# Expert sums by accumulating DMAs and a three-pass low-precision split of some second products in a fused convolution and mixture-of-experts kernel

### What does this kernel compute?

```python
top_w, top_i = jax.lax.top_k(xf @ Wg + bg, 2)
top_w = jax.nn.softmax(top_w, axis=-1)
w_dense = jnp.sum(jax.nn.one_hot(top_i, 8) * top_w[..., None], axis=1)
for e in range(8):
    h = jax.nn.gelu(xf @ W1[e] + b1[e], approximate=False)   # 64 -> 256
    out = out + w_dense[:, e:e + 1] * (h @ W2[e] + b2[e])    # 256 -> 64
```

### Which lines change?

The sum over experts is no longer added by GpSimd in groups 0 to 6: `weigh` of expert 0 writes `acc` itself (now two buffers, by group), and GpSimd issues for each further expert a DMA that adds `wy` to `acc`, after the DMA before it has landed. Group 7 keeps additions by engines. For the pairs (expert of a group) in `SPLIT`, the fp32 second product is replaced by three 16-bit passes: fp16 high half of W2 times the upper 16 bits of h, bf16 low half of W2 times the same, and high W2 times the bf16 low half of h. The upper half of h is a strided view; the low halves are subtracted by VectorE, for the units 10 and 11 (expert 5) of groups 1 to 6 by GpSimd. GpSimd splits W2 once, at the end of turn 0. The hunks left out only rename `acc` and its semaphore counts in the last group.

```diff
@@ -38,6 +38,23 @@
 LATE = 2
 WBUFS = 4
 HALF = GT // 2
+
+SPLIT = {1: (3, 5, 7), 2: (0, 3, 5, 7), 3: (0, 3, 5, 7), 4: (0, 3, 5, 7), 5: (0, 2, 3, 5, 7), 6: (0, 2, 3, 5, 6, 7), 7: (0, 1, 2, 3, 4, 5)}
+POOL_UNITS = {g: (10, 11) for g in range(1, 7)}
+LOW_BUFS = 4
+
+
+def is_split(g, e):
+    return e in SPLIT.get(g, ())
+
+
+def on_pool(g, c):
+    return c in POOL_UNITS.get(g, ())
+
+
+def lows_until(g, c, pool):
+    return sum(1 for i in range(g + 1) for n in range(UNITS if i < g else c + 1)
+               if is_split(i, n // HALVES) and on_pool(i, n) == pool)
 
 
 def build(nc, x, W_in, dt_bias, A_log, D_param, ln_gamma, ln_beta, W_out, Wg, bg, W1, b1, W2, b2, out):
@@ -76,6 +93,8 @@
         b2_c = sb("b2_c", [P, EXPERTS])
         w1_hi = sb("w1_hi", [P, EXPERTS * HIDDEN], F16)
         w1_lo = sb("w1_lo", [P, EXPERTS * HIDDEN], F16)
+        w2_hi = sb("w2_hi", [P, UNITS, C], F16)
+        w2_lo = sb("w2_lo", [P, UNITS, C], BF16)
         wg_hi = sb("wg_hi", [P, 2 * EXPERTS], F16)
         wg_lo = sb("wg_lo", [P, 2 * EXPERTS], F16)
         wc_pad = sb("wc_pad", [C, IMAGES, P])
@@ -156,9 +175,10 @@
         wd = sb("wd", [P, TILES, EXPERTS])
         wdt = sb("wdt", [TILES * EXPERTS, P])
         h32 = [sb(f"h32_{i}", [P, GT]) for i in range(BUFS)]
+        h_lo = [sb(f"h_lo{i}", [P, GT], BF16) for i in range(LOW_BUFS)]
         gb = [sb(f"gb{i}", [P, HALF]) for i in range(EXPERTS)]
         wy = [sb(f"wy{i}", [P, HALF]) for i in range(WBUFS)]
-        acc = sb("acc", [P, HALF])
+        acc = [sb(f"acc{i}", [P, HALF]) for i in range(2)]
         out_s = sb("out_s", [P, TILES, C])
         gates_dram = nc.dram_tensor("gates_dram", [GROUPS, TILES * EXPERTS, P], F32, kind="Internal").ap()
 
@@ -181,8 +201,8 @@
             om_ready x1_ready stats2_ready mdiff2_ready m22_ready msum2_ready mq2_ready veps2_ready
             rstd2_ready xc2_ready xf_ready xs_hi xs_ready xt_psum xt_sbuf logits_psum lg_ready top_ready
             idx_ready gap_ready tanh_ready gates_ready hot_ready hw_ready wd_ready
-            wdt_psum wdt_sbuf gates_stored z_psum h_ready mm2_done wy_ready acc_added
-            flipped out_ready out_done""".split()
+            wdt_psum wdt_sbuf gates_stored z_psum h_ready mm2_done wy_ready acc_added acc_by_dma
+            flipped out_ready out_done w2_high w2_split low_by_dve low_by_pool""".split()
         S = {n: sem(n) for n in names}
         gb_loaded = [sem(f"gb_loaded{e}") for e in range(EXPERTS)]
 
@@ -251,6 +271,7 @@
             return t.bitcast(BF16).rearrange("p (n half) -> p n half", half=2)[:, :, 1]
 
         v_hi = [upper(t[:, :]) for t in v]
+        h_hi = [upper(t[:, :]) for t in h32]
         rg_hi = upper(rg[:, :])
 
         def turns(turn):
@@ -270,21 +291,33 @@
 
             return IMAGES * (g - 1) + b
 
-        def added(g, e):
-
-            return (EXPERTS - 1) * g + e
+        def wait_added(eng, g, e):
+
+            if g < GROUPS - 1:
+                eng.wait_ge(S["acc_by_dma"], 16 * ((EXPERTS - 1) * g + e))
+            elif e > 0:
+                eng.wait_ge(S["acc_added"], e)
 
         def add_expert(eng, g, e):
 
             eng.wait_ge(S["wy_ready"], EXPERTS * g + e + 1)
-            if e == 1:
-                if g > 0:
-                    eng.wait_ge(S["flipped"], g)
-                first = wy[0]
+            if e > 1:
+                wait_added(eng, g, e - 1)
+            elif 0 < g < GROUPS - 1:
+                wait_added(eng, g - 1, EXPERTS - 1)
+            if g < GROUPS - 1:
+                eng.dma_start(acc[g % 2][:, :], wy[e % WBUFS][:, :], accum_op=ALU.add).then_inc(S["acc_by_dma"], 16)
             else:
-                eng.wait_ge(S["acc_added"], added(g, e - 1))
-                first = acc
-            eng.tensor_tensor(acc[:, :], first[:, :], wy[e % WBUFS][:, :], ALU.add).then_inc(S["acc_added"], 1)
+                eng.tensor_tensor(acc[g % 2][:, :], acc[g % 2][:, :], wy[e % WBUFS][:, :],
+                                  ALU.add).then_inc(S["acc_added"], 1)
+
+        def low_of_h(eng, g, c, done):
+
+            e = c // HALVES
+            eng.wait_ge(S["h_ready"], UNITS * g + c + 1)
+            eng.wait_ge(S["mm2_done"], EXPERTS * g + e - LOW_BUFS // HALVES + 1)
+            eng.tensor_tensor(h_lo[c % LOW_BUFS][:, :], h32[c % BUFS][:, :], h_hi[c % BUFS],
+                              ALU.subtract).then_inc(S[done], 1)
 
         N_CONV, N_FFN = 16 * 7, 16 * 4
 
@@ -436,9 +469,29 @@
                 scales(0)
                 scales_in(3)
 
+            def split_w2():
+
+                pool.wait_ge(ffn_loaded, N_FFN)
+                pool.tensor_copy(w2_hi[:, :, :], w2_s[:, :, :]).then_inc(S["w2_high"], 1)
+                pool.wait_ge(S["w2_high"], 1)
+                pool.tensor_tensor(w2_lo[:, :, :], w2_s[:, :, :], w2_hi[:, :, :],
+                                   ALU.subtract).then_inc(S["w2_split"], 1)
+
+            def lows(g, e):
+
+                for c in range(HALVES * e, HALVES * (e + 1)):
+                    if is_split(g, e) and on_pool(g, c):
+                        low_of_h(pool, g, c, "low_by_pool")
+
             def turn(g):
                 a, d = g + 1, g + 4
                 for p in range(EXPERTS):
+                    if p > 0:
+                        lows(g, p - 1)
+                    elif g > 0:
+                        lows(g - 1, EXPERTS - 1)
+                    if p == 7 and g == 0:
+                        split_w2()
                     if p >= 5:
                         add_expert(pool, g, p - 4)
                     if p < 4 and g > 0:
@@ -888,12 +941,32 @@
                     pe.wait_ge(S["wy_ready"], EXPERTS * g + e - 1)
                 else:
                     pe.wait_ge(S["o_copied"], copied(FILL_Y, 0))
-                for c in range(HALVES * e, HALVES * (e + 1)):
+                if not is_split(g, e):
+                    for c in range(HALVES * e, HALVES * (e + 1)):
+                        for k in range(2):
+                            ins = pe.matmul(y_p[e % 2][k * C:(k + 1) * C, :], w2_s[:, c, :],
+                                            h32[c % BUFS][:, k * HALF:(k + 1) * HALF],
+                                            start=(c == HALVES * e), stop=(c == HALVES * e + 1),
+                                            skip_group_check=True)
+                    ins.then_inc(S["mm2_done"], 1)
+                    return
+                pe.wait_ge(S["w2_split"], 1)
+                last = HALVES * (e + 1) - 1
+                for c in range(HALVES * e, last + 1):
+                    for w in (w2_hi, w2_lo):
+                        for k in range(2):
+                            pe.matmul(y_p[e % 2][k * C:(k + 1) * C, :], w[:, c, :],
+                                      h_hi[c % BUFS][:, k * HALF:(k + 1) * HALF],
+                                      start=(c == HALVES * e and w is w2_hi), stop=False, skip_group_check=True)
+                if lows_until(g, last, False) > 0:
+                    pe.wait_ge(S["low_by_dve"], lows_until(g, last, False))
+                if lows_until(g, last, True) > 0:
+                    pe.wait_ge(S["low_by_pool"], lows_until(g, last, True))
+                for c in range(HALVES * e, last + 1):
                     for k in range(2):
-                        ins = pe.matmul(y_p[e % 2][k * C:(k + 1) * C, :], w2_s[:, c, :],
-                                        h32[c % BUFS][:, k * HALF:(k + 1) * HALF],
-                                        start=(c == HALVES * e), stop=(c == HALVES * e + 1),
-                                        skip_group_check=True)
+                        ins = pe.matmul(y_p[e % 2][k * C:(k + 1) * C, :], w2_hi[:, c, :],
+                                        h_lo[c % LOW_BUFS][:, k * HALF:(k + 1) * HALF],
+                                        start=False, stop=(c == last), skip_group_check=True)
                 ins.then_inc(S["mm2_done"], 1)
 
             def logits_of(g):
@@ -920,13 +993,13 @@
 
             def flip_sum(g):
 
-                pe.wait_ge(S["acc_added"], added(g, EXPERTS - 1))
+                wait_added(pe, g, EXPERTS - 1)
                 if g < GROUPS - 2:
                     pe.wait_ge(S["lg_ready"], g + 3)
                 else:
                     pe.wait_ge(S["wdt_sbuf"], GROUPS)
                 for q in range(TILES // 2):
-                    ins = pe.transpose(sum_p[:, q * P:(q + 1) * P], acc[:, q * P:(q + 1) * P], ident[:, :])
+                    ins = pe.transpose(sum_p[:, q * P:(q + 1) * P], acc[g % 2][:, q * P:(q + 1) * P], ident[:, :])
                 ins.then_inc(S["flipped"], 1)
 
             def last_second_product():
...
@@ -1359,15 +1432,24 @@
                 dve.wait_ge(S["hw_ready"], g + 1)
                 dve.tensor_tensor(wd[:, :, :], hw1[:, :, :], hw2[:, :, :], ALU.add).then_inc(S["wd_ready"], 1)
 
+            def lows(g, e):
+
+                for c in range(HALVES * e, HALVES * (e + 1)):
+                    if is_split(g, e) and not on_pool(g, c):
```

(25 more changed lines are left out.)

### What does the profiler show before the change?

One profiled execution on the slowest core, in us unless ns is written; L12 is line 12 of the kernel. 1 busy time (PEld: TensorE's weight loads), 2 busy tenths in 40 slices (PEclk: granted clock), 3 DMA queues, 4 the chain that ended last, 5 costly groups with the idle time before them and its releaser, 6 DMA issues.

```text
span 312.3 us, 6681 instructions
## 1 busy us (share of the span) xinstructions
PE 288.9 (92%) x2307; PEld 127.9 (41%) x2307; DVE 224.9 (72%) x720; ACT 213.5 (68%) x418; POOL 151.4 (48%) x125
## 2 busy tenths in 40 slices
PE   2987978999799999999999999999999999999995
PEld 2876843543243344343444334343434323323232
DVE  4997894799558896989699896787767465922135
ACT  1454597697479776977788777976667676556650
POOL 5242425737650498409970798137802681433061
PEclk9999799999799999999999999999999999999999
DMA  3990001820173127101630146012720173127111
GB/s 86 212 189 8 3 0 34 192 52 0 29 176 73 36 61 181 35 2 49 164 98 3 38 118 128 28 35 48 164 65 16 42 172 79 35 60 181 37 34 34
DMA packets 48065, 23.38 MB, mean 75 GB/s; under 512 B 6928, under 2 KB 47520, under 8 KB 48032
## 3 DMA queue, kind: packets, MB, share of 16 engines
q1 hardware_dynamic: 47152, 22.92, 30.9%
q10 hardware_dynamic: 880, 0.05, 0.2%
HBM read 20.59 MB, written 2.36 MB: 73 GB/s over the span
## 4 chain that ended last, share of the span: by engine, by line
PE 58%; DVE 8%; ACT 7%; issue 6%; POOL 2%; DVEq 0%; ACTq 0%; POOLq 0%
PE bank L893 28%; PE bank L879 20%; ACT h L609 4%; PE bank L848 2%; ACT L539 2%; PE bank L782 2%; DVE hw L1357 1%; DVE wd L1360 1%; PE bank L808 1%; PE bank L864 1%; PE bank L908 1%; PE bank L816 1%; ACT L543 1%; PE bank L929 1%; POOL rstd L408 1%
## 5 line engine op out<-in xcount | busy, mean ns | idle before, releaser
L609 ACT ACTIVATE h<-bank,b_c 128x1024 f32<-128x1024 f32 x128 | 136.2, 1113 | 40.3 <-PE bank L879 39.5
L893 PE MATMUL bank<-h,w_s 128*64 128x512 f32 x504 | 123.3, 611 | 0.0
L1370 DVE SCALAR_TENSOR_TENSOR wy<-bank,b_c,gb 128x512 f32<-128x512 f32 x63 | 46.8, 746 | 48.3 <-PE bank L893 48.2
L879 PE MATMUL bank<-xt,w_hi 64*128 64x512 f16 x512 | 76.9, 379 | 1.0 <-ACT h L609 0.7
L287 POOL TENSOR_TENSOR acc<-acc,wy 128x512 f32<-128x512 f32 x46 | 65.2, 1417 | 14.6 <-DVE wy L1370 12.0
L893 PEld LDWEIGHTS bank<-h,w_s 128*64 128x64 f32 x504 | 30.9, 137 | 52.4 <-issue 50.3
L287 POOL TENSOR_TENSOR acc<-wy 128x512 f32<-128x512 f32 x8 | 10.1, 1268 | 84.5 <-PE bank L929 83.0
L879 PE MATMUL bank<-xt,w_lo 64*128 64x512 f16 x256 | 48.6, 376 | 0.0
L879 PEld LDWEIGHTS bank<-xt,w_hi 64*128 64x128 f16 x512 | 19.4, 94 | 42.2 <-ACT h L609 18.7
L1097 DVE BATCH_NORM_STATS2 st<-x 128x6 f32<-128x64 f32 x128 | 17.7, 212 | 16.9 <-POOL x L424 13.2
L387 POOL TENSOR_TENSOR rstd<-veps,neg_half 128x8 f32<-128x8 f32 x8 | 14.2, 1773 | 23.1 <-DVE veps L1111 22.0
(11 more groups left out here) (138 smaller groups left out, 420.2 us busy)
## 6 DMA issues: line engine op xcount, KB each, us to landing
gb<-gates_dram SPq DMA_DIRECT2D x128, 128.0 KB, 4.8
out_dram<-out_s SPq DMA_DIRECT2D x7, 256.0 KB, 2.3
w<-in_L_ffn_W_dram SPq DMA_DIRECT2D x2, 512.0 KB, 6.0
x<-in_x_dram SPq DMA_DIRECT2D x2, 256.0 KB, 3.1
x<-in_x_dram SPq DMA_DIRECT2D x1, 512.0 KB, 3.9
w_s<-in_L_ffn_W_dram SPq DMA_DIRECT2D x1, 512.0 KB, 7.8
gates_dram<-wdt SPq DMA_DIRECT2D x8, 32.0 KB, 1.8
out_dram<-out_s SPq DMA_DIRECT2D x2, 128.0 KB, 1.8
```

What stands on the lines that cost most here:

```text
L609: act.activation(h32[c % BUFS][:, :], z_p[c % 2][:, :], ACT.Gelu, bias=b1_c[:, c:c + 1], scale=1.0 / WSCALE).then_inc(S["h_ready"], 1)
L879: ins = pe.matmul(z_p[c % 2][:, k * HALF:(k + 1) * HALF], w[rows, c * P:(c + 1) * P], xt[g % 2][rows, part * HALF:(part + 1) * HALF], star ...
L893: ins = pe.matmul(y_p[e % 2][k * C:(k + 1) * C, :], w2_s[:, c, :], h32[c % BUFS][:, k * HALF:(k + 1) * HALF], start=(c == HALVES * e), sto ...
L1370: dve.scalar_tensor_tensor(out=wy[e % WBUFS][:, :], in0=y_p[e % 2], scalar=b2_c[:, e:e + 1], in1=gb[e][:, :], op0=ALU.add, op1=ALU.mult).t ...
```

### What were the times without the change?

| | |
|---|---|
| median of 3 runs | 315.15 us (314.41 to 315.63) |
| profiled execution: its time / span | 314.11 / 312.3 us |
| busy, share of the span: PE, DVE, ACT, POOL | 92%, 72%, 68%, 48% |
| PE, second products (L893): records, mean | 504, 611 ns |
| PE, first products with w_hi (L879): records, mean | 512, 379 ns |
| chain that ended last: second products, first products, gelu | 28%, 20%, 4% |
| gate load of 128 KB, issue to landing | 4.8 us |
| output store of 256 KB, issue to landing | 2.3 us |
| DMA engines busy, 130 to 165 us | 27% |

### What was predicted before the run?

TensorE was taken to set the time in mid-kernel. 315.2 - 3.2 (turns 1 to 4) - 7.3 (turns 5 to 7) + 1.9 (sums as transfers) = 306.6 us; predicted 306.5 us, range 301 to 314.

### Faster or slower?

The kernel now needs 7.1% more time.

The changed kernel takes 338.4 us in the median (335.9 to 340.9) against 315.2 us: a ratio of 1.071 with a 95% interval of 1.064 to 1.079. That is slower by 23 us and outside the range of 301 to 314 us. The profiled execution took 335.9 us, its span is 334.0 us.

What follows compares the result with a forecast made beforehand.

Steps and rivals of the forecast that it cites:

- Sums stay hidden if one lands within a pair, about 4 us: Sums as DMA transfers: hidden if each lands within about 4 us; 1.9 us set against that.
- The rival that I priced at 335 us: Seven serial sums a turn at 5.5 us each stretch six turns from 33.8 to 38 us; about 335 us, slower 0.12.
- In turns 5 to 7 DVE has room, their products give 7.3 us in full: Turns 5 to 7: DVE, 15.49 us busy in the last 42 us, has room; 17 split products give 7.3 us.
- Half of turns 1 to 4 is kept, VectorE needs about 33 us a turn: Turns 1 to 4: with DVE needing about 33 us a turn, half of 6.5 us is kept, 3.2 us.
- as I had estimated from a 768-column one: Low half on DVE: an undisturbed one takes about 1.25 us, from rg_lo of 768 columns at 0.96 us.
- That other operations get shorter without GpSimd's additions: DVE operations beside POOL work: taking the sums off POOL shortens them, an estimated 3 us a turn back.
- TensorE sheds 0.43 us a product, 13.8 us, all on the path: Second products: three 16-bit passes save 0.43 us for each of 32 split products, 13.8 us, all on the path.

### Why was the prediction wrong?

I forecast 306.5 us, from 13.8 us that TensorE sheds, a part of it lost to VectorE in turns 1 to 4, and sums hidden behind the rest. The measured time is 338.4 us, against 315.2 us before.

**The main cause.** Two things that the change adds each cost more than the shorter products give, and each was shown alone. The sums by accumulating DMAs are a serial chain: alone they took 327.3 us against 314.3 us, 3 us of it lost ahead of the first transpose, where W2 is split too. The low halves of h are the other: splits with sums by GpSimd took 348.7 us, and 303.2 us once only the low halves were left out. Together, from the runs: 303.2 us with the shorter products alone; 324.3 us with the DMA sums added (+21); 337.5 us with the low halves too, the mean of the three runs compared (+13, with a percent of spread between runs). The two overlap, as the low halves cost 45 us where GpSimd adds and 13 us where DMAs add. Those 13 us are mostly a matter of mid-kernel: of 10.8 us of span between the profiled executions, 7.8 us lie in the three intervals where VectorE is 97% busy.

**Sums stay hidden if one lands within a pair, about 4 us: the step that failed first.** I sized a transfer by a 256 KB store (2.3 us) and a gate load (4.8 us), set 1.9 us against it, and named the chain as a risk only. The term measured 21 us with the shorter products in place, and 13 us alone. In the changed kernel an accumulating DMA lands in 3.2 us at best, 3.6 us in the median and up to 6.6 us, and 0.5 us pass until the next is issued. In the kernel with DMA sums alone the landings of 5.5 to 7 us lie where the gate loads are issued, most of those of 3.3 us between these bursts. Seven make 34 us. A median hid this: a chain is priced by the sum of its links, slow ones too. The 4 us were also the mid-kernel figure (33.85 / 8); the turns shrink to 28.1 us at the end, 3.5 us an expert, and to 24.1 us with shorter products. With the odd experts' sums in a second chain (left out of the output), same number and bytes of transfers, the time without low halves fell from 324.3 to 304.9 us, so the serial wait is the cause. The rival that I priced at 335 us, seven sums of 5.5 us each in a row, was therefore the right mechanism for the transfers, but put in the wrong turns: not six turns at 38 us, but the last three at 31 to 35 us. That 335 us lies near the measured time is luck, since it had nothing for the low halves, and the chain alone gave 327.3 us.

The Trainium skill's page "DMA: Bandwidth & Descriptors" (Rules for kernel authors) says that an accumulate reads its destination and writes it later with nothing holding the bytes in between, so that one has to wait for the earlier DMA's semaphore. That is the reason for the wait between the sums; no run here shows what happens without it. The same page (Anatomy of one DMA) gives about 2.0 us of fixed cost for a DMA issued from GpSimd, beside a part that grows with the bytes. No run here separates the two; no accumulating transfer of 256 KB landed under 3.2 us, and the same bytes took up to 6.6 us.

**In turns 5 to 7 DVE has room, their products give 7.3 us in full: did not hold.** I read 15.49 us busy in the last 42 us, less than half of these turns, and did not add the load to one expert's step. Where GpSimd adds, there is no room: splits in groups 5 to 7 alone cost 13.7 us (328.9 against 315.3 us). In the last turn `weigh` and two low halves take 4.04 us of VectorE in a row beside an addition of GpSimd, more than the 3.5 us that the whole expert took, and between the last two transposes VectorE is busy 31.23 of 32.3 us, 9.88 of 28.1 us before. In the changed kernel itself VectorE does have room in the last two intervals between transposes (22.8 of 32.0 and 29.6 of 34.7 us busy, 2.93 us for an expert), but the gain does not come out, as the chain of sums sets the time of the last one: it is 34.6 us long, and still 32.4 us when the low halves are left out.

**Half of turns 1 to 4 is kept, VectorE needs about 33 us a turn: false.** In mid-kernel a turn after takes 34.8, 37.2 and 35.0 us, with VectorE busy 33.9, 36.1 and 34.1 us of it, 97%. A low half costs 1.21 us undisturbed, as I had estimated from a 768-column one, but 1.41 us in the mean (1.60 us with sums by GpSimd), because some run beside GpSimd work. That other operations get shorter without GpSimd's additions was sized fairly at 3 us a turn: with DMA sums alone VectorE is busy 199.6 instead of 224.9 us, 25.3 us or 3.6 us for each of seven turns. But with the low halves more than half of it is lost again: the changed kernel's VectorE is busy 284.6 us, which is 199.6 + 71.0 for its low halves + 14.0. Two of the operations that got longer, in VectorE's timeline of the changed kernel:

```profile
144.80 3.40 DVE L1419 TENSOR_TENSOR hot<-iota,idx 128x64 f32<-128x64 f32 x2
...
152.75 3.51 DVE L1320 TENSOR_TENSOR v<-v,da 128x1024 f32<-128x1024 f32 x1
```

Before, the two took 0.36 and 1.74 us. The first ran beside GpSimd's two low halves (143.93 to 147.97 us), the second beside two other GpSimd operations that follow a sum's issue at 151.91 us (152.47 to 155.18 us).

**TensorE sheds 0.43 us a product, 13.8 us, all on the path: right in size, but not all on the path.** Without low halves and with sums by GpSimd the kernel is 14.1 us shorter behind its first transpose, 0.44 us for each of 32 products. Net it is 11.2 us by the medians, 11.7 us by the spans, as the first transpose starts 2.4 us later. Under the DMA chain only 3 us come out (327.3 to 324.3 us).

**A term that the sum did not have.** In every kernel with this change the first transpose starts later than the 105.36 us of before: 108.3 us in the changed one, 107.4 to 110.6 us in the others. GpSimd's 3.8 us for splitting W2 lie in that stretch, but part of the delay is often there before it (1.4 us in the changed kernel by its first second product, 51.56 against 50.13 us). No kernel ran without the splitting, so its share is not shown.

What stays open: how much of a late landing is due to the gate loads and how much to anything else, as no kernel was run with fewer gate loads; what the 12 low halves on GpSimd cost, as they were left out only together with VectorE's 52; and TensorE's clock. The mean granted clock is 0.96 in the changed kernel against 0.99 before, and TensorE is busy 285.7 us, against 274.1 us for the same 2435 instructions in the kernel with shorter products alone (0.99). Behind its last transpose, for which TensorE had waited 4.46 us, it is 0.81, where it is 1.00 before; no run tells what that adds.

### What carries over to other kernels?

Price a serial chain of transfers as the sum of its links, issue gaps and crowded moments included, against the shortest stretch that it must fit, not against the mean one; if it does not fit, see first whether it can be divided. When work moves to an engine with idle time, add it per step of the pipeline: an engine at 35% is full once the added operations of one step and the one that the next engine waits for are longer than the step, each at the time it takes beside the other engines' work. Of a gain on the busiest engine (11 us here) little comes out (3 us here) until whatever runs beside it fits into the shorter step.

### What did the runs show of the hardware?

A low half on VectorE and an addition on GpSimd did not run at the same time: in the kernel with splits in groups 5 to 7 a low half takes 1.21 us alone and 2.3 us when GpSimd adds beside it, and that addition takes 2.18 to 2.20 us instead of 1.26 us. The Trainium skill's page "SBUF — State Buffer" (SBUF: two separate sides) says that a VectorE operation with two SBUF inputs and a GpSimd operation that reads SBUF take a shared port pair as an exclusive lock for a whole instruction. The trace agrees: the sum of the two undisturbed times, 2.5 us, is close to what each lasts when they meet. An accumulating DMA of 256 KB occupied GpSimd for 0.86 us only, where the addition took 1.4 us in the mean, so it does take load off both engines (GpSimd 151.4 to 128.5 us busy, VectorE 224.9 to 199.6 us, in the kernel with DMA sums alone), and its price is latency.
